# Threading the first mean aggregation of a two-layer graph network through the build of its adjacency matrix

## The chip, the cores and the metric

One core of one Trainium2 chip. The metric is device microseconds of one execution of the whole program. The kernel before takes 1552.0 us (median of three runs, 1551.83 to 1553.9).

## What is computed

A graph with 3125 nodes of 128 features and 103125 typed edges (4 types), sorted by target, goes through two pre-normed residual layers. With `h = relu(layernorm(x))`:

```python
def _sage_conv(x, src, dst, W_l, b_l, W_r):
    agg = segment_sum(x[src], dst); cnt = segment_sum(ones, dst)
    mean = agg / maximum(cnt, 1.0)[:, None]
    out = mean @ W_l.T + b_l + x @ W_r.T
    return out / maximum(sqrt(sum(out * out, axis=-1)), 1e-12)
# layer 0: sage_conv, relu, batch norm (gamma, beta), sage_conv; added to x
# layer 1: three steps of
t = einsum('nd,kod->kno', h, W_et) + b_et[:, None, :]
a = segment_sum(t[etypes, src], dst)
h = gru_cell(a, h)
# then gate(h, features) * (h @ j_w.T + j_b); added to x
```

Both segment sums are done as matrix products with a dense matrix of edge counts.

## The kernel before, in words

**Stages.** Nodes are taken in 25 tiles of 128 (the last with 53). (1) A histogram finds where each target's edges begin, and indirect DMAs on GpSimd's queue fetch up to 64 edge slots for every target (`slots`). The slots are turned and unpacked into keys in three rounds (`CHUNKS`). (2) The *build* makes, for every tile of 128 targets, a count of edges from every source and type, and an untyped count. (3) The *first aggregation* multiplies the normed features with the untyped counts, in 7 chunks of 512 targets (the last with 53), and computes the first convolution. (4) The *second aggregation* does so for the second convolution and makes the layer norm of layer 1 beside it. (5) Three message steps of 25 tiles each multiply by the typed counts, which are read back from DRAM, and do the recurrent cell. (6) The output gate.

**The build, per tile.** VectorE's `tile_hots` (L1011) writes one-hot codes: 8 instructions at L1024, 5 at L1030, 7 at L1036, into one of two buffers, so it may start tile j when TensorE is through with tile j-2. TensorE's `build` (L382) makes two targets with one matmul of 128x125 (L390), 64 matmuls a tile, in groups of 8. A group fills two of the eight PSUM banks, so four groups are in flight; before group g it waits until group g-4 is out (`free_banks`, L377). ScalarE's `evict` (L683) copies the 100 typed columns of each pair, 128x800 a group, into the staging half `blk[:, j % 2]` (L694), and the untyped 128x200 of each fourth group (L692). VectorE's `all_out` (L998, instruction L1003) takes the untyped 128x200 of the other three, straight to where the aggregation reads them (`au16`), threaded into the one-hots of the next tile. SyncE's `store(j)` (L262) writes each tile's 1600 KB to `adj` in DRAM; ScalarE waits for a staging half to be stored two tiles later.

**Beside the build.** GpSimd normalises the features when the slots are free (L332 to L339: 25 scale-and-shift instructions, a relu, a 16-bit copy `hi0` and the rest `lo0`). SyncE, between the stores of tiles 7 and 8, writes the reciprocal degrees to DRAM (L271) and reads them back broadcast to all lanes as `invb` and `anyb` (L275).

**The aggregations.** TensorE's loop does for chunk g two 512-column products for each of 25 source tiles (L511 and L512, high and low half of the features). `steps_beside(g)` (L463) says at which source tile the smaller steps of the chunks before are put: `turn_in`, `project` (L433), `squares` (L447), `turn_out`, `turn_norm`. On VectorE each chunk has `mean` (L1088), `normed` (L1104: maximum L1109, reciprocal L1112, product L1114 or L1117, and in the first aggregation the batch-norm statistics L1124), `low_half` (L1129) or `add_norm` (L1137), and, in the first aggregation, `look` (L1078): 25 instructions in all that OR the untyped counts together to find a count over 15, 4 or 5 a chunk. Whether one is found decides, after the flags of L1182 to L1187, if the general kernel is run instead.

**Message steps.** SyncE loads a tile of `adj` (12800 bytes a lane); TensorE does 50 products a tile (L551), whose moving operand `a4[:, q, :, 0:few]` (L549) is 512 bytes in one run. The order of work is written out by hand on every engine; each queue runs in order.

Of the kernel before, what the change touches and what calls it, by code (L numbers as in the profile page):

```python
# [7 lines left out]
P = 128  # L8
# [70 lines left out]
TG8 = PAIRS // GP  # L79
# [5 lines left out]
FEW_G = -(-FEW // (2 * GP))  # L85
GROUPS = (Q - 1) * TG8 + FEW_G
# [10 lines left out]
def dense_kernel(nc, x, src_r, dst_r, typ_r, weights, biases, b_et, consts, out, redo):  # L97


    with ExitStack() as ctx:  # L100
        def sb(name, shape, dt=F32):
            return ctx.enter_context(nc.sbuf_tensor("d_" + name, shape, dt))

        adj = nc.dram_tensor("adj", [Q, P, K * Q * P], U8, kind="Internal").ap()
# [25 lines left out]
        au = by_tile.bitcast(F8).rearrange("p j (q n) -> p j q n", q=Q)  # L130
        au16 = by_tile.bitcast(U16).rearrange("p j (q n) -> p j q n", q=Q)
# [9 lines left out]
        blk = sb("blk", [P, 4, Q * P * K], U8)  # L141
        stage16 = blk[:, :, :].bitcast(U16).rearrange("p s (x n) -> p s x n", n=PAIRS)
        blkf = blk[:, :, :].rearrange("p a n -> p (a n)").bitcast(F32)
        hT = blkf[:, 0:NP]
        half_words = lambda base, i: base[:, i * (NP // 2):(i + 1) * (NP // 2)].bitcast(F16).rearrange("p (q f) -> p q f", q=Q)
        hi1, lo1 = (half_words(blkf[:, NP:2 * NP], i) for i in range(2))
        invb = blkf[:, 2 * NP:3 * NP]
        anyb = blkf[:, 3 * NP:4 * NP]
        hi0, lo0 = (half_words(flat_x, i) for i in range(2))
        hi, lo = (half_words(flat_rows, i) for i in range(2))  # L150
# [4 lines left out]
        dstr, dstn, order = (anyb[:, i * KW:(i + 1) * KW].bitcast(I32) for i in range(3))  # L155
        HS = HB * GR
        lowi, highi, hight = (blkf[:, 3 * KW + i * SAMPLES:3 * KW + (i + 1) * SAMPLES].bitcast(I32) for i in range(3))
        low16, high16 = (blkf[:, 4 * KW + i * HS // 2:4 * KW + (i + 1) * HS // 2].bitcast(F16) for i in range(2))
# [34 lines left out]
        AW = K * Q * P  # L193
        atile = [wide[:, 8 * NP + i * AW:8 * NP + (i + 1) * AW] for i in range(4)]
# [9 lines left out]
        fresh = meanT[0][:, 0:P]  # L204
        gate_of = (sums[0], sums[1])
# [5 lines left out]
            slots_mine slots_as_f kt_psum kt_copied slots_free inv_made inv_written inv_read atl_made bet_zero  # L211
            bet_in c4_psum c4_copied oh_ready ps_ready typed_out all_out tile_stored0 tile_stored1 dve_step pool_step
# [14 lines left out]
        groups_of = lambda j: TG8 if j < Q - 1 else FEW_G  # L227


        act_takes = lambda g: g % 4 == 3  # L230
        dve_groups = lambda g: g - g // 4
# [7 lines left out]
        def _(sp):  # L239
# [22 lines left out]
            def store(j):  # L262

                sp.wait_ge(s["typed_out"], j * TG8 + groups_of(j))
                sp.dma_start(adj[j], blk[:, j % 2]).then_inc(s["tile_stored%d" % (j % 2)], 16)

            for j in range(8):
                store(j)
            sp.wait_ge(s["inv_made"], 1)
            for i in range(2):  # L270
                sp.dma_start(inv_dram[i].rearrange("m r h -> r m h"), inv_any[:, i, :].rearrange("r (m h) -> r m h", h=2))\  # L271
                  .then_inc(s["inv_written"], 16)
            sp.wait_ge(s["inv_written"], 32)
            for i, dst in enumerate((invb, anyb)):
                sp.dma_start(dst, inv_dram[i].rearrange("m r h -> (m r h)")[0:NP].partition_broadcast(P))\  # L275
                  .then_inc(s["inv_read"], 16)
            for j in range(8, Q):
                store(j)
# [9 lines left out]
            def load(c, i):  # L288
                sp.dma_start(atile[i], adj[bass.ds(c, 1)].rearrange("o p n -> (o p) n"))\
                  .then_inc(s["a_loaded%d" % i], 16)  # L290
# [24 lines left out]
        def _(pool):  # L315
# [15 lines left out]
            for q in range(Q):  # L331
                ins = pool.tensor_scalar(rows[:, q, :], xr[:, q, :], rstd[:, q:q + 1], shift[:, q:q + 1], ALU.mult, ALU.add)  # L332
# [1537 lines left out]
```

## Time and profile before

| | |
|---|---|
| median of the runs | 1552.0 us |
| the profiled execution, its own time | 1552.58 us |
| its span, first to last instruction | 1550.8 us |
| TensorE busy | 1329.2 us (86%) |
| VectorE busy | 587.6 us (38%) |
| ScalarE busy | 372.4 us (24%) |
| GpSimd busy | 72.2 us (5%) |
| mean granted TensorE clock | 0.943 |

How to read it: times in the rows are us from the start of the span; "x" is the number of instructions in a group; what stands in brackets or after the second bar is the idle time of the engine before the instructions, and what ended it. An instruction's duration includes its own latency, so two that follow each other overlap by some 0.1 to 0.2 us; in the chain of waits each piece is counted up to the start of the next. PE is TensorE, DVE VectorE, ACT ScalarE, POOL GpSimd, SP SyncE; a q behind the name is the engine's own queue. The granted clock is a share of 2.4 GHz, and 0.50 is the lower of its two levels.

### The profile page before, as it was taken

Reading aid. Unit: us, or ns where it says so; the run is one execution under the profiler, and the core shown is the slowest. Engines: PE = TensorE matmul, PEld = TensorE weight load, DVE = VectorE, ACT = ScalarE, POOL = GpSimd, SP = SyncE. Lnnn points to the kernel's source line nnn. Section 1 sums busy time; section 2 is a strip of 40 time slices with the busy share of each in tenths; the row PEclk is TensorE's granted clock in tenths of the full one; section 3 lists DMA queues with packets and bytes.
Section 4 is the critical chain, followed back from the end, with each engine's and each line's share of the span. In section 5 each row is a group of like instructions: output and inputs, shape, how many; then the busy total and the mean of one; then the engine's idle time right before and its main releaser. Section 6 shows DMA issues by size and latency. Waiting matters only on the chain.

```text
span 1550.8 us, 21351 instructions
## 1 busy us (share of the span) xinstructions
PE 1329.2 (86%) x8007; PEld 779.2 (50%) x8007; DVE 587.6 (38%) x1683; ACT 372.4 (24%) x761; POOL 72.2 (5%) x61
## 2 busy tenths in 40 slices
PE   1233556699998899999999999999998999999996
PEld 1233445444444455555555655555555555555553
DVE  5899879858666211111111111111112111111113
ACT  0333778812133311111111111111112111111111
POOL 3509000000000000000000000000000000000000
PEclk9866879999999699999999999999999999999997
DMA  6122565500101333333331233333333333333301
GB/s 214 56 85 86 189 257 234 249 7 1 42 1 41 129 128 127 127 127 127 127 124 36 102 123 124 124 127 127 127 127 127 127 127 127 127 124 121 118 18 43
DMA packets 25713, 176.48 MB, mean 114 GB/s; under 512 B 5883, under 2 KB 9250, under 8 KB 12738
## 3 DMA queue, kind: packets, MB, share of 16 engines
q1 hardware_dynamic: 24834, 175.01, 29.7%
q0 software_dynamic: 832, 0.85, 0.3%
q8 instruction: 28, 0.46, 0.1%
q14 instruction: 19, 0.16, 0.0%
HBM read 129.92 MB, written 45.93 MB: 113 GB/s over the span
## 4 chain that ended last, share of the span: by engine, by line
PE 76%; DVE 16%; ACT 3%; DMA 3%; issue 1%; SPq 1%; DVEq 0%; ACTq 0%
PE banks L551 51%; PE banks L566 4%; PE banks L511 4%; PE banks L512 4%; DVE d_work L1024 4%; DVE d_work L1030 3%; PE banks L574 2%; PE banks L575 2%; DVE d_wide L1003 2%; DVE d_work L1036 1%; ACT d_blk L694 1%; PE banks L577 1%; PE banks L576 1%; DMA adj<-d_blk 1%; DMA d_inv_dram<-d_inv_any 1%
## 5 line engine op out<-in xcount | busy, mean ns | idle before, releaser
L551 PE MATMUL banks<-d_wide,d_rows 128*128 128x512 fp8e4 (+1 forms) x3750 | 819.2, 376 | 0.9 <-ACT d_wide L762 0.9
L551 PEld LDWEIGHTS banks<-d_wide,d_rows 128*128 128x128 f16 x3750 | 369.3, 99 | 395.2 <-issue 1.1
L390 PE MATMUL banks<-d_work 128*128 128x125 fp8e5 x1568 | 121.6, 244 | 134.3 <-DVE d_wide L1003 86.2
L1219 DVE SCALAR_TENSOR_TENSOR d_work<-banks,d_bias,d_work 128x128 f32<-128x128 f32 (+1 forms) x75 | 26.1, 348 | 497.8 <-ACT d_work L820 497.8
L390 PEld LDWEIGHTS banks<-d_work 128*128 128x128 fp8e5 x1568 | 108.0, 111 | 148.2 <-issue 65.9
L694 ACT ACTIVATE d_blk<-banks 128x800 uint16<-128x800 f32 x196 | 155.3, 860 | 98.4 <-PE banks L390 82.4
L819 ACT ACTIVATE d_work<-banks,d_brz 128x128 f32<-128x128 f32 (+1 forms) x75 | 27.4, 365 | 533.8 <-PE banks L577 533.8
L1211 DVE SCALAR_TENSOR_TENSOR d_blk<-banks,d_blk 128x128 f32 x72 | 21.0, 291 | 236.4 <-ACT d_blk L808 236.4
L566 PE MATMUL banks<-d_wide,d_w 128*128 128x128 f32 (+1 forms) x600 | 80.5, 278 | 0.0
L808 ACT ACTIVATE d_blk<-banks 128x128 f32 x72 | 19.9, 277 | 248.5 <-PE banks L559 248.5
L1024 DVE SCALAR_TENSOR_TENSOR d_work<-d_wide 128x256 int32<-128x256 bf16 x200 | 78.8, 449 | 0.2
L566 PEld LDWEIGHTS banks<-d_wide,d_w 128*128 128x128 f32 x600 | 74.3, 194 | 5.7
L574 PE MATMUL banks<-d_work,d_w 128*128 128x128 f32 (+1 forms) x300 | 59.6, 281 | 5.3 <-DVE d_work L1217 5.3
L1030 DVE SCALAR_TENSOR_TENSOR d_work<-d_wide 128x320 int32<-128x320 bf16 x125 | 62.3, 543 | 0.0
L511 PE MATMUL banks<-d_wide,d_xr 128*128 128x512 fp8e4 (+1 forms) x175 | 59.7, 358 | 2.1 <-ACT d_blk L694 2.1
L511 PE MATMUL banks<-d_wide,d_blk 128*128 128x512 fp8e4 (+1 forms) x175 | 60.3, 359 | 0.5 <-DVE d_blk L1133 0.5
L574 PEld LDWEIGHTS banks<-d_work,d_w 128*128 128x128 f32 x300 | 52.4, 196 | 16.4 <-DVE d_work L1217 6.0
L512 PE MATMUL banks<-d_wide,d_blk 128*128 128x512 fp8e4 (+1 forms) x175 | 60.1, 359 | 0.0
L512 PE MATMUL banks<-d_wide,d_xr 128*128 128x512 fp8e4 (+1 forms) x175 | 59.5, 357 | 0.0
L575 PE MATMUL banks<-d_blk,d_w 128*128 (+2 forms) x300 | 59.5, 281 | 0.0
L1003 DVE TENSOR_SCALAR d_wide<-banks 128x200 uint16<-128x200 f32 x147 | 51.4, 349 | 16.5 <-ACT d_blk L694 16.5
L575 PEld LDWEIGHTS banks<-d_blk,d_w 128*128 128x128 f32 x300 | 47.0, 198 | 0.0
(194 smaller groups left out, 1021.6 us busy)
## 6 DMA issues: line engine op xcount, KB each, us to landing
d_wide<-adj SPq DMA_DIRECT2D x73, 1600.0 KB, 6.8
adj<-d_blk SPq DMA_DIRECT2D x25, 1600.0 KB, 5.3
shifted<-d_blk SPq DMA_DIRECT2D x8, 408.0 KB, 4.3
d_blk<-d_inv_dram SPq DMA_DIRECT2D x2, 1600.0 KB, 8.9
out<-d_xr SPq DMA_DIRECT2D x6, 256.0 KB
d_w<-weights SPq DMA_DIRECT2D x1, 1088.0 KB
d_blk<-dst_r SPq DMA_DIRECT2D x2, 408.0 KB, 4.7
d_rows<-shifted,d_row_at POOLq DMA_INDIRECT x26, 2.6
```

Of the source, the lines that this page charges most:

```text
L390: ins = pe.matmul(B[:, 2 * (g % 4) + i // 4, (i % 4) * HQ:(i % 4 + 1) * HQ], oh_low[:, buf, n, :], oh_high[:, buf, n, 0:HQ], start=True, s ...
L511: pe.matmul(got, high[:, q, :], edges, start=q == 0, stop=False)
L512: ins = pe.matmul(got, low[:, q, :], edges, start=False, stop=q == Q - 1)
L551: ins = pe.matmul(B[:, bank, 0:K * few], part[:, q, :], a4[:, q, :, 0:few], start=q == 0 and part is hi, stop=q == last_q and part is lo)
L566: ins = pe.matmul(B[:, 7, 0:few], w[:, WET + k, :], sums[bank][:, k * few:(k + 1) * few], start=k == 0, stop=k == K - 1)
L574: pe.matmul(B[:, 3, m * P:m * P + few], w[:, WIH + m, :], aT[:, 0:few], start=True, stop=False)
L575: pe.matmul(B[:, 3, m * P:m * P + few], w[:, WHH + m, :], hT[:, at], start=False, stop=True)
L694: act.activation(stage16[:, j % 2, :, at].rearrange("p x (h i) -> p x h i", h=2), made[:, 0:K * Q], ACT.Copy, scale=64.0).then_inc(s["type ...
L819: act.activation(rT[:, 0:few], B[:, 3, 0:few], ACT.Sigmoid, bias=brz[:, 0:1]).then_inc(s["sig_done"], 1)
L1003: dve.tensor_scalar(au16[:, j, :, at].rearrange("p q (h i) -> p q h i", h=2), made[:, K * Q:HQ], 64.0, None, ALU.mult).then_inc(s["all_out ...
L1024: dve.scalar_tensor_tensor(out=low_r[:, b, i], in0=lows[:, j], scalar=float(LREP * i), in1=bits(w_low, j).unsqueeze(2).to_broadcast([P, PA ...
L1030: dve.scalar_tensor_tensor(out=q_r[:, b, i], in0=qs[:, j], scalar=float(QREP * i), in1=bits(w_typ, j).unsqueeze(2).to_broadcast([P, PAIRS, ...
```

## The change

- **One eviction.** A group's 125 columns of each pair (typed and untyped, 128x1000) leave PSUM in one instruction, into one of three staging blocks of 64 targets (a *unit*; 49 units of 4 groups, 196 groups as before). ScalarE does all groups but 9, which VectorE does (`on_dve`: the second group of units 14, 18, ..., 46). `all_out` is gone.
- **Stores.** SyncE stores each unit twice: the untyped quarter to where the aggregation reads it (SBUF to SBUF, 1600 bytes a lane), and the typed part to `adj`. `adj` now has two halves of 64 targets a tile.
- **PSUM.** Three groups are in flight (banks 0 to 5). Bank 6 takes the products of chunks 0 to 4; bank 7 the turned slots, the turned inputs and the small steps of chunks 0 to 3.
- **The first aggregation in the build.** From group 57 on, TensorE puts two products behind each group: 25 groups in 32 make a chunk, chunks 0 to 3 wholly and 11 of 25 source tiles of chunk 4. `project`, `squares`, `turn_out` of these chunks are put behind groups, and ScalarE's and VectorE's parts of them between their own instructions.
- **First norm.** The features are normed by ScalarE (25 instructions of 128x128 and one 128x3200 copy, behind units 8 to 12), and `lo0` is made by VectorE after tile 7. GpSimd computes none of it.
- **Degrees.** They go out and back on GpSimd's queue: `invb` as soon as it is written, `anyb` when all units are stored.
- **Weights.** 4 of 17 matrices are loaded at the start, the others after chunk 3's norm; their place holds the small tiles of chunks 0 to 3.
- **Flags.** The 25 `look` instructions move to the second aggregation: 7 before `normed(7)`, 9 each after `mean(8)` and `mean(9)`; the flags and the comparisons of L1193 to chunks 11 and 12.
- **Message steps.** The moving operand is read as 4 x 2 runs of 64 bytes.

The core of the diff (declarations and unchanged arithmetic left out):

```diff
...
+HP = PAIRS // 2
+GU = HP // GP
+UNITS = -(-N // (2 * HP))
+GROUPS = UNITS * GU
+SLOT_BANKS = 3
+STAGES = 3
...
+FIRST = 57
+PER = 32
+IN_BUILD = (GROUPS - FIRST) // PER
+LN_AT = 8
+LOW_AT = 7
+FLAG_AT = 2 * NS - 3
...
-            sp.dma_start(w[:, :, :], weights).then_inc(s["loaded"], 16)
+            sp.dma_start(w[:, 0:4, :], weights[:, 0:4, :]).then_inc(s["loaded"], 16)
...
+            for u in range(UNITS):
+                sp.wait_ge(s["act_out"], by_act((u + 1) * GU))
+                if by_dve((u + 1) * GU):
+                    sp.wait_ge(s["dve_out"], by_dve((u + 1) * GU))
+                b = u % STAGES
+                sp.dma_start(by_unit[:, u], staged[:, b, K * UB:]).then_inc(s["unit_stored%d" % b], 16)
+                sp.dma_start(adj[u // 2, :, u % 2], staged[:, b, 0:K * UB]).then_inc(s["unit_stored%d" % b], 16)
+            sp.wait_ge(s["sg_done"], IN_BUILD)
+            sp.dma_start(w[:, 4:NW, :], weights[:, 4:NW, :]).then_inc(s["w_in"], 16)
...
+            pool.wait_ge(s["inv_made"], 1)
+            for i in range(2):
+                pool.dma_start(inv_dram[i].rearrange("m r h -> r m h"), inv_any[:, i, :].rearrange("r (m h) -> r m h", h=2))\
+                    .then_inc(s["inv_written"], 16)
+            pool.wait_ge(s["inv_written"], 32)
+            nodes = lambda i: inv_dram[i].rearrange("m r h -> (m r h)")[0:NP].partition_broadcast(P)
+            pool.dma_start(invb, nodes(0)).then_inc(s["inv_in"], 16)
...
+            def build(u):
+                j, buf = u // 2, u // 2 % 2
                 pe.wait_ge(s["oh_ready"], j + 1)
+                for g in range(u * GU, (u + 1) * GU):
+                    if g >= SLOT_BANKS:
+                        free_banks(g - SLOT_BANKS)
...
+                    beside(g)
+            def beside(g):
+                if g < FIRST:
+                    return
+                c, o = divmod(g - FIRST, PER)
+                if c == 0 and o % 3 == 0 and o // 3 < NS:
+                    turn_in(o // 3)
+                if o < Q:
+                    products_of(c, o)
+                if o == 29:
+                    project(c, 7)
+                if c and o == 3:
+                    squares(c - 1, 7)
+                if c and o == 18:
+                    turn_out(c - 1, 7)
...
+                a4 = atile[i].bitcast(F8).rearrange("p (h q k d) -> p q k h d", h=2, k=K, q=Q)
+                edges = a4[:, q] if few == P else a4[:, q, :, 0, 0:few]
...
+            def evict(u):
+                if u >= STAGES:
+                    act.wait_ge(s["unit_stored%d" % (u % STAGES)], u // STAGES * 32)
+                for g in range(u * GU, (u + 1) * GU):
+                    if not on_dve(g):
+                        act.wait_ge(s["ps_ready"], g + 1)
+                        act.activation(place(g), made(g), ACT.Copy, scale=64.0).then_inc(s["act_out"], 1)
+                    beside(g)
...
+                c, o = divmod(g - FIRST, PER)
+                if c == 0 and o % 3 == 1 and o // 3 < NS:
+                    turn_in(o // 3)
+                if o == 30:
+                    square(c)
+                if c and o == 9:
+                    root(c - 1)
+                if c and o == 19:
+                    turn_out(c - 1)
...
+            TILE0 = FIRST // (2 * GU)
+            def chunk_mean(j):
+                c, o = divmod(j - TILE0 - 4, PER // (2 * GU))
+                if o == 0 and in_build(c) and c >= 0:
+                    if c == 0:
+                        dve.wait_ge(s["inv_in"], 16)
+                    mean(c)
+            def chunk_rest(j):
+                c, o = divmod(j - TILE0 - 5, PER // (2 * GU))
+                if o == 0 and in_build(c) and c >= 0:
+                    greatest(c)
+                if o == 1 and in_build(c) and c >= 0:
+                    normed(c)
+                if o == 2 and in_build(c) and c >= 0:
+                    low_half(c)
...
+                if j == LOW_AT:
+                    dve.wait_ge(s["hi_ready"], 1)
+                    dve.tensor_tensor(half_flat(lo0), flat_rows, half_flat(hi0), ALU.subtract).then_inc(s["lo_ready"], 1)
...
             mean(NS)
+            for x in range(7):
+                look(x)
             normed(NS)
...
             for g in range(NS + 2, 2 * NS):
                 mean(g - 1)
+                if g < FLAG_AT:
+                    for x in range(7 + 9 * (g - NS - 2), 16 + 9 * (g - NS - 2)):
+                        look(x)
+                if g == FLAG_AT:
+                    found()
```

## Rows read from the trace of the kernel before

**Rows 1.** Busy time by stretch: PE, PEld, DVE, ACT, POOL (instructions), granted clock, DMA share, GB/s.
```profile
187.00:203.00 16.00, 0.91 (x17) 0.77 (x15) 1.68 (x6) 1.42 (x2) 0.00 (x0) 0.63 0.99 370
203.00:306.00 103.00, 64.87 (x896) 57.41 (x896) 100.53 (x360) 92.13 (x144) 0.00 (x0) 0.91 0.55 228
306.00:393.00 87.00, 84.43 (x374) 40.13 (x374) 57.95 (x71) 15.67 (x26) 0.00 (x0) 0.98 0.05 22
```
**Rows 2.** TensorE in order of time: groups of tiles 23 and 24, and the first product.
```profile
294.97 1.93 PE L390 MATMUL banks<-d_work 128*128 128x125 fp8e5 x32 [1.61 <-DVE d_work L1036]
...
302.25 1.93 PE L390 MATMUL banks<-d_work 128*128 128x125 fp8e5 x32 [1.61 <-DVE d_work L1036]
306.28 0.39 PE L511 MATMUL banks<-d_wide,d_xr 128*128 128x512 fp8e4 x1 [2.09 <-ACT d_blk L694]
```
**Rows 3.** Chain of waits, tiles 7 to 11: start, length, what.
```profile
159.01 0.28 DVE d_wide L1003
...
167.11 0.23 ACT d_wide L692
167.34 2.92 ACT d_blk L694 x4
...
172.10 14.24 DMA d_inv_dram<-d_inv_any
...
187.20 14.36 DMA adj<-d_blk
```
**Rows 4.** VectorE in order of time: first one-hots of tile 4, and two of tile 6.
```profile
118.08 2.36 DVE L1024 SCALAR_TENSOR_TENSOR d_work<-d_wide 128x256 int32<-128x256 bf16 x6
...
135.92 8.34 DVE L1024 SCALAR_TENSOR_TENSOR d_work<-d_wide 128x256 int32<-128x256 bf16 x2
```
**Rows 5.** GpSimd in order of time, first norm.
```profile
135.54 8.34 POOL L335 TENSOR_SCALAR d_rows<-d_rows 128x3200 f32<-128x3200 f32 x1
```
**Rows 6.** Chain of waits, the loads at the start.
```profile
26.00 7.30 DMA d_bias<-biases
```
**Rows 7.** ScalarE by line, whole span.
```profile
L730 ACT ACTIVATE d_work<-d_xr,d_shift,d_rstd 128x128 f32<-128x128 f32 x25 | 10.4, 482 | 3.1 <-DVE d_shift L949 3.1
L744 ACT ACTIVATE d_work<-banks,d_bias 128x512 f32<-128x512 f32 (+1 forms) x14 | 8.9, 635 | 47.7 <-PE banks L444 47.7
```
**Rows 8.** VectorE by line, first aggregation (306 to 393 us).
```profile
L1083 DVE TENSOR_TENSOR d_work<-d_work,d_wide 128x800 int32<-128x800 int32 x23 | 22.8, 990 | 0.6
L1112 DVE RECIPROCAL d_work<-d_work 128x512 f32<-128x512 f32 x5 | 16.8, 3353 | 3.5 <-ACT d_work L750 3.5
L1124 DVE BATCH_NORM_STATS2 d_st<-d_blk 128x6 f32<-128x125 f32 x20 | 4.3, 278 | 0.2
```
**Rows 9.** Chain of waits, end of the first aggregation: project(5) starts at 393.37.
```profile
384.62 0.86 PE banks L450 x2
...
389.80 0.44 PE banks L413 x4
...
393.37 1.10 PE banks L443 x2
```
**Rows 10.** TensorE in order of time, chunk 0: products over four runs of 128 bytes.
```profile
310.56 0.38 PE L511 MATMUL banks<-d_wide,d_xr 128*128 128x512 fp8e4 x1
...
318.98 0.38 PE L512 MATMUL banks<-d_wide,d_xr 128*128 128x512 fp8e4 x1
```
**Rows 11.** VectorE in order of time: one round of the second aggregation.
```profile
430.88 0.67 DVE L1095 SCALAR_TENSOR_TENSOR d_work<-banks,d_blk 128x512 f32<-128x512 f32 x1
...
439.24 0.69 DVE L1109 TENSOR_SCALAR d_work<-banks 128x512 f32<-128x512 f32 x1 [1.07 <-PE banks L450]
...
444.85 0.69 DVE L1095 SCALAR_TENSOR_TENSOR d_work<-banks,d_blk 128x512 f32<-128x512 f32 x1 [0.15 <-PE banks L512]
```
**Rows 12.** TensorE in order of time, message step: products over one run of 512 bytes.
```profile
599.70 5.78 PE L551 MATMUL banks<-d_wide,d_rows 128*128 128x512 fp8e4 x26
605.31 0.27 PE L559 MATMUL banks<-d_con,d_work 128*128 128x128 f32 x1
```

More of the change, by code:

```diff
@@ L605, in _ @@
             last_q = Q - 1
+            pe.wait_ge(s["w_in"], 16)
             pe.wait_ge(s["ln_lo"], NS - 1)
@@ new lines, in evict, with first_rows @@
+            def evict(u):
[6 more added lines that the diff above has]
+                    beside(g)
+            def first_rows(a, b):
+                for q in range(a, b):
+                    ins = act.activation(rows[:, q, :], xr[:, q, :], ACT.Relu, bias=shift[:, q:q + 1], scale=rstd[:, q:q + 1])
+                ins.then_inc(s["rows_ready"], 1)
@@ new lines, in greatest, with normed @@
+            def greatest(g):
+                z = SIZES[g % NS]
+                bank, dst = (7, root_b) if in_build(g) else (3, rT)
+                dve.wait_ge(s["sg_ssq"], g + 1)
+                dve.tensor_single_scalar(dst[:, 0:z], B[:, bank, 0:z], 1e-24, ALU.max).then_inc(s["sg_max"], 1)
+            def normed(g):
+                n, c = divmod(g, NS)
+                z = SIZES[c]
+                at = slice(c * SC, c * SC + z)
+                if not in_build(g):
+                    greatest(g)
+                root, inverse, kept = (root_b, root_b, out_b) if in_build(g) else (nT, zT, aT)
+                dve.wait_ge(s["sg_std"], g + 1)
+                dve.wait_ge(s["sg_out"], g + 1)
+                link(dve.reciprocal(inverse[:, 0:z], root[:, 0:z]))
+                if n == 0:
+                    ins = dve.scalar_tensor_tensor(out=hT[:, at], in0=kept[:, 0:z], scalar=0.0, in1=inverse[:, 0:z],
+                                                   op0=ALU.max, op1=ALU.mult)
+                else:
+                    ins = dve.tensor_tensor(hT[:, at], kept[:, 0:z], inverse[:, 0:z], ALU.mult)
+                ins.then_inc(s["sg_done"], 1)
+                if n == 0:
+                    dve.wait_ge(s["sg_done"], g + 1)
+                    for q in range(Q):
+                        if c * SC < (q + 1) * (N // Q) <= c * SC + z:
+                            ins = dve.bn_stats(st6[:, q, :], hT[:, q * (N // Q):(q + 1) * (N // Q)])
+                    link(ins)
@@ L1015, in tile_hots @@
                 if j >= 2:
-                    dve.wait_ge(s["ps_ready"], (j - 1) * TG8)
-                left = [g for g in range((j - 1) * TG8, j * TG8) if j and not act_takes(g)]
-                def turn():
-                    if left:
-                        all_out(j - 1, left.pop(0))
+                    dve.wait_ge(s["ps_ready"], (j - 1) * 2 * GU)
                 for i in range(HL // LREP):
```

495 lines of the change are left out of this document (237 added, 258 removed).

## Prediction

> **What bounds the kernel now.** The busy time by stretch comes first. From 203 to 306 us, twelve and a half tiles of the build, VectorE works 100.5 of 103 us, ScalarE 92.1, TensorE 64.9; from 306 to 393 us, the first aggregation, TensorE works 84.4 of 87 and ScalarE 15.7 [rows 1]. Two stages lie one behind the other, each bound by an engine that has room in the other; the change puts them together. Next the order of time: tile 24's groups start 7.28 us after tile 23's, behind VectorE's last one-hot, and the products start at 306.28 [rows 2]. The chain of waits shows two stalls in the build. Two one-hots of tile 6 take 8.34 us where six of tile 4 take 2.36, and end with GpSimd's relu, which starts 0.4 us before them [rows 4, 5]: 7.6 us lost on these two, and GpSimd's next passes follow. And a store waits until the degrees are out and back: 14.24 us, then 14.36 us until it has landed itself [rows 3], in which no engine computes for most of 16 us [rows 1].
>
> **The sum** is made against the profiled execution (1552.58 us, span 1550.8), 0.6 above the median.
>
> *To tile 4 (now at 118.1 [rows 4]).* The first loads are a piece of the chain [rows 6]; 13 of 17 matrices fewer are 832 KB, at 370 GB/s [rows 1] 2.2 us. Tile 2's one-hots lose five untyped evictions of 0.28 us [rows 3], 1.4. Twice the chain goes through eight evictions of ScalarE, whose length changes: 0.73 us for 800 columns and 0.23 for 200 [rows 3] give 0.83 ns a column and 0.90 us for 1000, so 7.2 for eight where it is now 6.3 plus waits for the slow first matmuls: +1.1 in both. Tile 4 starts at 115.6.
>
> *Groups 32 to 56.* VectorE needs 7.28 - 6 x 0.28 = 5.6 us a tile without `all_out` [rows 2, 3] and no longer sets the pace; GpSimd's stall goes, since it computes nothing here. ScalarE does: 25 x 0.90 = 22.5, first norm 10.5 (25 instructions of some 0.42, 0.48 less overlap [rows 7]), its copy of 3200 columns 2.7 (0.83 ns a column). First eviction of tile 4 at 115.6 + 5.6 + 0.7 = 121.9; group 57 at 157.6. `lo0` (3.4 to 4.3 us on VectorE by 512 columns in 0.69 [rows 11]) lies beside groups 52 to 56 (4.5 us); were it late, the first product would be, and all PE has queued.
>
> *A round of 32 groups, one chunk.* ScalarE: 30 x 0.90, and square, copy, root, turn of 0.6 each [rows 7]: 29.4. TensorE at full clock: 32 x 0.48 (1.93 / 4 [rows 2]), 50 products of 0.216 (39 in 8.42 us [rows 10]), project 1.7, squares 0.9, turn 0.4 (by [rows 9]): 29.2. VectorE: 4 x 5.6, reciprocal 3.35, four statistics 0.9 [rows 8], four passes of 0.69 [rows 11], two evictions of 1000 columns, no row: above 0.28 and below 1.35 (0.69 x 1000 / 512), taken as 1.2: 31.8. Three nearly equal engines with three groups in flight don't overlap wholly: in the 25 groups with products TensorE needs 0.91 a group to ScalarE's 0.90, 24.1 with squares and turn; in the other seven ScalarE sets 7.5. That is 31.6. And where VectorE has `normed` (3.35 + 0.69 + 0.9 = 4.9) and an eviction beside its one-hots, 11.7 us against a tile of 8 with one tile of lead, TensorE waits for the next codes; I put that at 2.5 us. So 34 a round. 139 groups at 34 / 32, less 2.5 for the first round, are 145; the seven `turn_in` add 3.4. **Last eviction at 306.0; now the first product waits for it until 306.3 [rows 2].** What the stalls and VectorE's evictions took is spent on the products.
>
> *To project(5).* 28 products of chunk 4 are left (6.0), then chunk 5 with project(4), squares(4) and turn_out(3), 13.8. VectorE: squares(4) end at 14.4, `normed(4)` 6.3, `low_half` and `mean(5)` 1.4: 22.1 behind the last eviction, where it is now 87.1 (306.3 to 393.4 [rows 2, 9]). **-65.0.** What follows, up to the second aggregation, is the same work. `anyb` and 832 KB of weights (2.5 MB, some 7 us at 370 GB/s) have 40 us of cover; without it they would cost their length.
>
> *Second aggregation.* VectorE's round goes from 430.88 to 444.85, 14.0 us with 1.07 idle for TensorE [rows 11], against TensorE's 10.8 for 50 products, 2.6 for project and squares and 0.9 for two turns, 14.3 [rows 9, 10]. Nine looks of 0.99 + 0.02 [rows 8] make two rounds 22.0, for add_norm and normed are behind them and TensorE's turn_out waits for normed: 2 x 7.8 = 15.6. The flags and comparisons, put at two looks' length each, move from rounds 7 and 8 to 11 and 12, which cancels but for 0.5. The seven looks lie in the wait for squares(7). **+16** (12 if the looks partly cover VectorE's waits for ScalarE in the round, 19 if they cover nothing, the 1.07 neither).
>
> *Message steps.* A moving operand in four runs of 128 bytes takes 0.216 us [rows 10], in one run of 512 bytes 5.61 / 26 = 0.216 [rows 12]: eight runs of 64 are taken as free.
>
> *Stores.* 1000 KB a unit, 2 MB in 8.5 us, is 240 GB/s to the 228 now [rows 1]; a staging block has two units, 8 us, to land. Free, if nothing is in the way.
>
> Sum: -0.3 - 65.0 + 16 = -49.3: 1503.3 against the profiled execution's own time, 1502.7 against the median, rounded to 1502.
>
> The degrees on GpSimd's queue I put at nothing: VectorE asks for `invb` some 65 us after they are made, and 28.6 us [rows 3] is what they took with a store. The Trainium skill ("DMA: Bandwidth & Descriptors", Issuing engines are not separate DMA queues) says that transfers of all queues run on the same 16 engines and that another issuing engine saves issue time only. By that rule the stores would still be delayed; it gives a rival below.
>
> **Rivals.**
> *Engines overlap better* (0.18): the build ends with ScalarE's own sum: 121.9 + 155 x 0.90 + 13.2 + 3.4 + 4 x 2.4 = 287.6, 18.5 less: 1484. For it: 3 groups in flight; against: the serial `normed` tile.
> *The round is longer* (0.17): TensorE's clock. It was granted 0.91 at 63% busy and 0.98 at 97% [rows 1]. If it stays at 0.91, TensorE's part is 32 and a round 37; with waits in each other's way 40: 139 / 32 x 6 = +26, 1529.
> *The store queue stalls still* (0.08): the engines are at 0.99 of their time while degrees and store land [rows 1]. If the units wait for the 28.6 us as now, less 8 of slack, +20: 1523. For it, the rule just named; against it, the queues can take turns, and then 1.6 MB more cost 4 us that the slack takes.
> *Slower than before* (0.05): the runs of 64 bytes. 3750 message products follow each other without a gap; 49 us are gone from 13 ns apiece on. A product takes 2.5 ns more than its 512 columns at 2.4 GHz (213.3); were that the price of starting a run that the four runs happened to hide, eight would cost 17.5 more: +66, 1569. Against it: four runs cost nothing over one [rows 10, 12]. The skill ("SBUF — State Buffer", note on cachelines in Door 1) has lines of 16 bytes with full bandwidth from two accesses to a line on; by that a run of 64 costs nothing, and no row here has one.
> *Nothing gained* (0.02): the products in TensorE's queue hold the groups up by all they save, a round of 46: within 0.2%.
>
> **How the numbers follow.** The forecast as summed, with 32 to 36 a round and 12 to 19 for the looks, 1490 to 1516: 0.50. Chance of faster by over 0.2% (3 us, what a measurement here can tell from no change): 0.50 + 0.18 + 0.17 + 0.08 = 0.93; same 0.02; slower 0.05. The range reaches to the faster and the longer build, 1482 to 1529; what is left out is the slow case, the null, and the tails.
>
> **What would show it.** Right: groups and products alternate from some 157 us; last eviction at 300 to 312; project(5) 22 us behind it; clock near 1.00 from 160 us on; TensorE idle some 8 us each in chunks 9 and 10, released by `normed`, which comes behind nine looks; no wait of ScalarE for a unit's store. Wrong: a last eviction beyond 325, ScalarE waiting for DMAs, a clock under 0.9 in the build, or message products over 0.22 us apart, which alone could bring it above 1552.

## The result, and the profile after

The changed kernel takes 1511.03 us (median of four runs, 1510.43 to 1511.89) beside 1552.83 of the kernel before (with a fourth run beside the three of 1552.0; 1551.83 to 1553.9): a ratio of 0.9731, with a 95% interval of 0.9714 to 0.9748. The forecast was 1502, the range 1482 to 1529. The profiled execution took 1511.89 us with a span of 1510.1; the one of before 1552.58 and 1550.8. So 40.7 us are gone where 49.3 were forecast, and this section looks for the 8.6 between them.

**The build and the first aggregation are one stage now.** Busy time by stretch of the kernel after (columns as in [rows 1]):

```profile
187.00:203.00 16.00, 15.04 (x159) 10.39 (x160) 13.89 (x46) 15.15 (x19) 0.00 (x0) 1.00 0.67 265
160.00:300.00 140.00, 125.44 (x1342) 89.22 (x1341) 127.03 (x374) 124.77 (x147) 0.00 (x0) 0.97 0.63 249
330.00:487.00 157.00, 121.47 (x541) 57.09 (x539) 103.16 (x181) 41.70 (x90) 0.20 (x1) 0.84 0.06 16
```

The first line is the stretch in which almost nothing computed before [rows 1]; now TensorE and ScalarE work 94 and 95% of it. In the second all three engines are at 89 to 91% of 140 us at once, where in [rows 1] VectorE alone was at 98% and TensorE at 63%, and the granted clock is 0.97. The third, the second aggregation, is the one that got worse: TensorE at 77% and a clock of 0.84.

TensorE in order of time, kernel after, where the first products come behind their groups:

```profile
159.29 0.63 PE L466 MATMUL banks<-d_wide,d_xr 128*128 128x512 fp8e4 x1
...
160.15 0.64 PE L405 MATMUL banks<-d_work 128*128 128x125 fp8e5 x8
160.62 0.38 PE L466 MATMUL banks<-d_wide,d_xr 128*128 128x512 fp8e4 x1
```

The first product is at 159.29, not at 306.28 [rows 2]. From there project(0) to project(3) start at 187.40, 221.69, 255.90 and 289.40: rounds of 34.3, 34.2 and 33.5. ScalarE's last eviction and the chain of waits around project(5), kernel after:

```profile
304.04 1.03 ACT L741 ACTIVATE d_blk<-banks 128x1000 uint16<-128x1000 f32 x1
```
```profile
325.32 2.10 issue
327.42 2.01 PE banks L490 x2
```

The build ends at 305.1 and project(5) starts 22.3 us later, at 327.4, where it was at 393.4 [rows 9]: 66.0 us earlier. Behind that point 25 us of the 66.0 are given back. TensorE's waits from 160 to 300 us (waited for: us in all, times, longest) show what is left in the round:

```profile
PE banks L405 <- DVE d_blk L1082: 8.1, 3, 2.7
PE banks L405 <- ACT d_blk L741: 6.4, 14, 1.0
```

L1082 is VectorE's eviction, L741 ScalarE's. No engine waits for a store. The three waits of 2.7 us are one in each round, where VectorE has `normed` ahead of an eviction in its queue. VectorE and TensorE in order of time at the first of them, kernel after:

```profile
203.56 3.35 DVE L1136 RECIPROCAL d_wide<-d_wide 128x512 f32<-128x512 f32 x1
...
210.59 1.20 DVE L1082 TENSOR_SCALAR d_blk<-banks 128x1000 uint16<-128x1000 f32 x1
```
```profile
211.93 1.00 PE L405 MATMUL banks<-d_work 128*128 128x125 fp8e5 x8 [2.72 <-DVE d_blk L1082]
212.72 0.63 PE L466 MATMUL banks<-d_wide,d_xr 128*128 128x512 fp8e4 x1
```

A group's eight matmuls take 1.00 us behind this wait, and 0.60 without one. The three rounds by themselves (columns as above):

```profile
187.40:221.70 34.30, 30.13 (x320) 21.32 (x317) 31.53 (x91) 29.66 (x35) 0.00 (x0) 0.95 0.61 241
221.70:255.90 34.20, 30.03 (x319) 21.29 (x317) 31.78 (x92) 29.59 (x35) 0.00 (x0) 0.95 0.61 241
255.90:289.40 33.50, 28.96 (x320) 20.33 (x317) 31.55 (x92) 29.43 (x35) 0.00 (x0) 1.00 0.62 246
```

Each round has its 2.7 us wait; behind two of them the granted clock falls for a while (mean 0.95), and these two rounds are 0.7 to 0.8 us longer than the third, which had 1.00 throughout.

**What is given back.** The times at which VectorE starts the mean of a chunk mark the rounds of the second aggregation. From mean(8) to mean(12) it is 430.88 to 487.57 before, four rounds of 14.2 on average, and 365.65 to 448.66 after: rounds of 24.9, 25.9, 16.3 and 16.0. That is 83.0 for 56.7, 26.3 us more. Nothing else behind project(5) differs by much: from there to the first message product it is 133.6 us before and 159.8 after, 26.2 more. VectorE in the first long round, kernel after:

```profile
365.65 0.69 DVE L1112 SCALAR_TENSOR_TENSOR d_work<-banks,d_blk 128x512 f32<-128x512 f32 x1
...
367.04 9.19 DVE L1097 TENSOR_TENSOR d_work<-d_work,d_wide 128x800 int32<-128x800 int32 x9
376.26 0.69 DVE L1247 TENSOR_TENSOR d_xr<-d_xr,banks 128x512 f32<-128x512 f32 x1
...
384.20 0.69 DVE L1125 TENSOR_SCALAR d_work<-banks 128x512 f32<-128x512 f32 x1 [2.01 <-PE banks L500]
...
390.54 0.69 DVE L1112 SCALAR_TENSOR_TENSOR d_work<-banks,d_blk 128x512 f32<-128x512 f32 x1 [0.87 <-PE banks L467]
```

ScalarE at the same time:

```profile
378.50 0.21 ACT L791 ACTIVATE d_rstd<-d_mv 128x4 f32<-128x4 f32 x1 [16.88 <-DVE d_mv L1017]
379.15 1.65 ACT L797 ACTIVATE d_work<-d_xr,d_shift,d_rstd 128x128 f32<-128x128 f32 x4 [0.45 <-DVE d_shift L1025]
380.83 0.63 ACT L801 ACTIVATE d_blk<-d_work 128x512 f16<-128x512 f32 x1
381.37 0.67 ACT L813 ACTIVATE d_work<-banks,d_bias 128x512 f32<-128x512 f32 x1
```

And TensorE:

```profile
372.26 1.02 PE L491 MATMUL banks<-d_blk,d_w 128*128 128x512 f32 x2
...
375.49 0.38 PE L467 MATMUL banks<-d_wide,d_rows 128*128 128x512 fp8e4 x1
382.09 2.07 PE L500 MATMUL banks<-d_work,d_ones 128*128 128x512 f32 x2 [6.21 <-ACT d_work L813]
383.95 0.63 PE L466 MATMUL banks<-d_wide,d_rows 128*128 128x512 fp8e4 x1
384.38 0.63 PE L467 MATMUL banks<-d_wide,d_rows 128*128 128x512 fp8e4 x1
```

Read from the bottom up. TensorE's squares (L500) wait 6.21 us for ScalarE's square (L813). That one's input, the product of project (L490, L491), had been ready since 373.3; ScalarE began it at 381.37, because its queue has the norm of another chunk (L791 to L801) ahead of it, and the norm needs VectorE's statistics, which stand behind nine looks (L1097, 9.19 us). While TensorE waits, its clock falls: the squares take 2.07 us, where those at 358.08 took 1.02, and the next products start 0.43 apart instead of 0.216 (mean granted clock from 382 to 386 us: 0.56). The next round has the same, with a wait of 8.30 us. The waits of TensorE from 330 to 487 us, kernel after:

```profile
PE banks L500 <- ACT d_work L813: 19.9, 5, 8.3
PE banks L430 <- DVE d_blk L1141: 6.0, 2, 3.7
```

**The message steps** are untouched by the runs of 64 bytes. TensorE in order of time, kernel after, a run of products in the message stage:

```profile
611.84 5.78 PE L592 MATMUL banks<-d_wide,d_blk 128*128 128x512 fp8e4 x26
617.45 0.27 PE L600 MATMUL banks<-d_con,d_work 128*128 128x128 f32 x1
```

26 products in 5.61 us, 0.216 each, exactly as in [rows 12]; from the first message product (487.2) to the span's end it is 1022.9 us, before 1023.8.

### The profile page after: what moved, and what is told of

Its sections match the earlier page's. It is cut to its first block, busy times and chain, and to the rows that moved or that the text cites. A ratio compares the mean times of both kernels' runs of the same rounds, so it can differ in the third digit from the quotient of the medians.

```text
span 1510.1 us, 21167 instructions
## 1 busy us (share of the span) xinstructions
PE 1325.6 (88%) x8007; PEld 775.0 (51%) x8007; DVE 547.6 (36%) x1546; ACT 392.5 (26%) x729; POOL 41.5 (3%) x37
## 4 chain that ended last, share of the span: by engine, by line
PE 76%; DVE 13%; ACT 7%; issue 2%; SPq 1%; DMA 1%; DVEq 0%; ACTq 0%
PE banks L592 52%; ACT d_blk L741 4%; PE banks L607 4%; PE banks L405 2%; PE banks L615 2%; PE banks L616 2%; PE banks L466 2%; PE banks L467 2%; DVE d_work L1097 2%; DVE d_work L1168 1%; PE banks L618 1%; PE banks L617 1%; PE banks L500 1%; PE banks L566 1%; DVE d_work L1175 1%
## 5 line engine op out<-in xcount | busy, mean ns | idle before, releaser
L592 PE MATMUL banks<-d_wide,d_blk 128*128 128x512 fp8e4 (+1 forms) x3750 | 817.9, 375 | 1.0 <-ACT d_wide L834 1.0
L592 PEld LDWEIGHTS banks<-d_wide,d_blk 128*128 128x128 f16 x3750 | 368.8, 99 | 394.6 <-issue 1.2
L405 PE MATMUL banks<-d_work 128*128 128x125 fp8e5 x1568 | 129.0, 239 | 80.8 <-DVE d_work L1179 51.3
L741 ACT ACTIVATE d_blk<-banks 128x1000 uint16<-128x1000 f32 x187 | 172.8, 1032 | 66.8 <-PE banks L405 66.4
L1323 DVE SCALAR_TENSOR_TENSOR d_blk<-banks,d_blk 128x128 f32 (+1 forms) x75 | 21.9, 292 | 246.1 <-ACT d_blk L884 246.1
L884 ACT ACTIVATE d_blk<-banks 128x128 f32 (+1 forms) x75 | 20.8, 278 | 252.8 <-PE banks L600 252.6
L1168 DVE SCALAR_TENSOR_TENSOR d_work<-d_wide 128x256 int32<-128x256 bf16 x200 | 70.0, 419 | 19.9 <-PE banks L405 19.6
L466 PE MATMUL banks<-d_wide,d_rows 128*128 128x512 fp8e4 (+1 forms) x175 | 62.3, 371 | 0.5 <-DVE d_rows L1157 0.5
L467 PE MATMUL banks<-d_wide,d_rows 128*128 128x512 fp8e4 (+1 forms) x175 | 62.0, 369 | 0.0
L1175 DVE SCALAR_TENSOR_TENSOR d_work<-d_wide 128x320 int32<-128x320 bf16 x125 | 52.4, 487 | 0.0
L890 ACT ACTIVATE d_wide<-banks 128x512 f32<-128x512 f32 (+1 forms) x75 | 43.1, 575 | 6.2 <-PE banks L592 5.7
```

The lines of the kernel that those rows point to most:

```text
L405: ins = pe.matmul(B[:, 2 * (g % SLOT_BANKS) + i // 4, (i % 4) * HQ:(i % 4 + 1) * HQ], oh_low[:, buf, n, :], oh_high[:, buf, n, 0:HQ], star ...
L466: pe.matmul(got, high[:, q, :], edges, start=q == 0, stop=False)
L467: ins = pe.matmul(got, low[:, q, :], edges, start=False, stop=q == Q - 1)
L592: ins = pe.matmul(B[:, bank, 0:K * few], part[:, q, :], edges, start=q == 0 and part is hi, stop=q == last_q and part is lo)
L741: act.activation(place(g), made(g), ACT.Copy, scale=64.0).then_inc(s["act_out"], 1)
L890: act.activation(sums[b][:, 0:K * few], B[:, b, 0:K * few], ACT.Copy, scale=UNSCALE).then_inc(s["s_out"], 1)
```

## The experiments

Kernels whose label begins with b are edits of the kernel before, those with a of the kernel after, those with s of a_spread. All ratios are to the kernel before, run beside them on the same chip (medians 1550.6 to 1551.6).

**What do the looks cost, and by what way?** Four edits of the kernel after, together on one chip. The first leaves the looks out.

```diff
-            for x in range(7):
-                look(x)
+            link(dve.memset(orw, 0))
             normed(NS)
...
-                if g < FLAG_AT:
-                    for x in range(7 + 9 * (g - NS - 2), 16 + 9 * (g - NS - 2)):
-                        look(x)
```

> The changed kernel with its 25 looks left out (the OR of the untyped counts is a zero; the flags are still computed from it). Theory: everything up to mean(7) came 64 us earlier than before, and the first message product only 40 us earlier, so that the looks cost about 25 us: 1511 - 25 = 1486, and rounds 9 and 10 of VectorE are 14 us each. Rival 1 (my forecast's size of the term): they cost 16, the rest of the loss is something else in rounds 9 and 10: 1495. Rival 2: the flags and comparisons in rounds 11 and 12 are a good part of it: still 1490 to 1495, with mean(11) and mean(12) falling further behind.

1489.71 us, ratio 0.9598 (0.9581 to 0.9615): 0.0133 less than the change has, 20.7 us. That lies between the 25 us of the theory and the 16 of the first rival. The rounds from mean(8) on are 15.5, 14.2, 16.3 and 16.0. So nearly all that the first two rounds are too long is the looks' (1.3 us of the first is not), and 2 us in each of the last two rounds are not theirs: those hold the flags and the comparisons. From project(5) to the first message product it is 137.6 us, 4.0 more than before.

The second only swaps two calls in ScalarE's queue.

```diff
+                square(g - 1)
                 if g >= NS + 2:
                     norm(g - 2 - NS)
-                square(g - 1)
                 root(g - 1)
```

> The changed kernel; in the second aggregation ScalarE does square before norm, otherwise as it is. Theory: the looks hold add_norm up, ScalarE waits in norm for it, and square, which is ready 9 us earlier, is queued behind norm, so TensorE waits for it at squares (8.3 us at most in the trace) with half its chunk still to do; with square first, rounds 9 and 10 fall from 24.9 and 25.9 us to VectorE's own sum of 22: 1504. Rival: VectorE's queue alone makes the rounds, and TensorE's wait is only its reflection: 1511 within 1.

1501.85 us, ratio 0.9685 (0.9669 to 0.9702), 0.0046 or 7 us under the change; its profiled execution, the fastest of its four, is 12.3 us shorter than that of the change. ScalarE in order of time, kernel a_square_first:

```profile
368.92 0.69 ACT L813 ACTIVATE d_work<-banks,d_bias 128x512 f32<-128x512 f32 x1 [10.42 <-PE banks L491]
369.51 0.68 ACT L814 ACTIVATE d_work<-banks,d_bias 128x512 f32<-128x512 f32 x1
375.38 0.20 ACT L791 ACTIVATE d_rstd<-d_mv 128x4 f32<-128x4 f32 x1 [5.20 <-DVE d_mv L1017]
```

The square no longer stands behind the norm, and TensorE's wait for it from 330 to 487 us is 0.5 us instead of 19.9. It waits elsewhere instead: 13.5 us in six waits of its turns (L430) for VectorE's `normed` (L1141), 6.0 before this edit. The rounds are 21.8, 21.4, 14.9 and 14.8, in sum 16.2 over those of before. The looks' own length is back to what the prediction gave it, and the last two rounds lost their 2 us as well.

The third puts the looks where VectorE waits anyway: 7 ahead of normed(4), 5 ahead of normed(5), one behind low_half(4), 5 ahead of normed(7), two each in add_norm(0) and add_norm(1) ahead of their wait for `ln_hi`, and the last three one by one. The fourth has both edits.

```diff
             mean(IN_BUILD)
+            looks(0, 7)
             normed(IN_BUILD)
...
             mean(IN_BUILD + 1)
+            looks(7, 12)
             normed(IN_BUILD + 1)
             mean(IN_BUILD + 2)
             low_half(IN_BUILD)
+            looks(12, 13)
...
+                looks(*{0: (18, 20), 1: (21, 23)}.get(c, (0, 0)))
                 dve.wait_ge(s["ln_hi"], c + 1)
```

> The changed kernel with the looks put where VectorE's rows show it idle: 7 behind mean(4), 5 behind mean(5), 1 behind low_half(4), 5 behind mean(7), 2 each in the wait for ScalarE's high half in add_norm(0) and (1), 1 each ahead of normed(8) and (9), 1 ahead of the flags. Theory: only looks outside an idle stretch cost: 1487 to 1490, faster than both. Rival: a look costs its 1 us wherever it stands in a chunk with a late norm (add_norm's and normed's chain): 1500 or more.

> Both of the last two edits. Theory: once the looks are spread, norm is not late and the order of square and norm is worth nothing: within 1.5 us of the spread kernel. Rival: the order is worth something by itself in every round (TensorE waits for square in rounds 8 to 12 too): 3 us or more under the spread kernel.

1491.99 us, ratio 0.9618 (0.9602 to 0.9634), and 1493.95, 0.9633 (0.9617 to 0.9649). Spread, the 25 looks cost 0.0020 or 3 us more than none, with intervals that overlap, in place of the change's 20.7. And with the looks away from it the order of ScalarE's queue is worth nothing that these runs can tell: it only decided how much of VectorE's delay became a stall of TensorE.

**What do the two stalls of the build owe to?** The kernel before gets one part of the change at a time. First the degrees on GpSimd's queue (VectorE's reduction of the order also moves ahead of their reciprocal).

```diff
-            sp.wait_ge(s["inv_made"], 1)
...
+            pool.wait_ge(s["inv_made"], 1)
+            for i in range(2):
+                pool.dma_start(inv_dram[i].rearrange("m r h -> r m h"), inv_any[:, i, :].rearrange("r (m h) -> r m h", h=2))\
+                    .then_inc(s["inv_written"], 16)
+            pool.wait_ge(s["inv_written"], 32)
```

> The kernel before with one part of the change: the degrees go out and back on GpSimd's queue (behind its first norm), both arrays during the build. Theory: the gap of 14.4 us in the build at 187 us goes, nothing takes its place: the ratio falls by 14 us, 1552 to 1538. Rival 1 (all queues share the 16 DMA engines): the stores still wait for the small writes, and half or more of the gap stays: 1545 or above. Rival 2: GpSimd's writing of the transfers holds VectorE's one-hots up, which shows as long L1024 or L1030: gain below 10.

1543.17 us, ratio 0.9943 (0.9927 to 0.9960): 0.0057 or 8.8 us gained, where the theory had 14. Of the 16 us in which almost nothing computed [rows 1], about half stay, which is near its first rival. ScalarE's waits from 118 to 310 us and the chain of waits, kernel b_degrees:

```profile
ACT d_blk L694 <- DMA adj<-d_blk: 7.5, 2, 4.2
```
```profile
164.62 0.74 ACT d_blk L694
165.38 13.86 DMA adj<-d_blk
179.26 0.85 ACT d_blk L694
```

The store has a queue of its own now and still takes 13.86 us to land, as long as behind the degrees (14.36 [rows 3]); only its start moved from 187.20 to 165.38. The two reads of the degrees, 1.6 MB each and 15.1 us to landing, are under way on the other queue. That is the mechanism of the prediction's third rival, in this kernel and not in the change. The Trainium skill ("DMA: Bandwidth & Descriptors", Issuing engines are not separate DMA queues) has the transfers of all queues on the same 16 engines; the trace agrees.

Then the first norm on ScalarE, two instructions behind each of tiles 4 to 16, its copy behind tile 17, and `lo0` on VectorE behind tile 19.

```diff
+                if 4 <= j < 17:
...
+                    for q in range(2 * (j - 4), min(2 * (j - 4) + 2, Q)):
+                        ins = act.activation(rows[:, q, :], xr[:, q, :], ACT.Relu, bias=shift[:, q:q + 1],
+                                             scale=rstd[:, q:q + 1])
```

> The kernel before with one other part: the first norm on ScalarE (two of 25 instructions behind each of tiles 4 to 16, the 3200-column copy behind 17) and lo0 on VectorE after tile 19; GpSimd computes none of it. Theory: the two long waits of VectorE's one-hots in tile 6 (16 us over a tile's 7.3) go, lo0 adds 3.4 to VectorE and ScalarE stays within its 1 us of idle time a tile: 1552 - 16 + 4 = 1540. Rival: ScalarE becomes the bound in tiles 4 to 17 and gives half back: 1546.

1539.55 us, ratio 0.9925 (0.9908 to 0.9941): 0.0075, 11.6 us. VectorE in order of time, kernel b_norm_act, the one-hots of tile 6:

```profile
133.19 2.12 DVE L1025 SCALAR_TENSOR_TENSOR d_work<-d_wide 128x256 int32<-128x256 bf16 x6
...
135.47 0.78 DVE L1025 SCALAR_TENSOR_TENSOR d_work<-d_wide 128x256 int32<-128x256 bf16 x2
```

The two that took 8.34 us beside GpSimd's relu [rows 4, 5] take 0.78 without it.

Last both edits together.

> Both of the last two edits. They remove two separate stalls of the same engine's queue, so the gains add: 1526. With it the rest of the change (threading, one eviction, two stores, looks) is worth 1526 - 1511 = 15 us as it stands, and 34 with the looks spread. Rival: the stalls hide one another (the store's queue catches up in the norm's stall): 1532 or more.

1531.12 us, ratio 0.9865 (0.9849 to 0.9882): 20.9 us, where the two parts alone sum to 20.4. So half of the change's 41.8 us can be had by these two repairs of the build, with the aggregation left where it was. The other half is all that the rest of the change brings as it stands (the threading, with the single eviction, the stores by unit and the moved looks, which were not taken apart), and 0.9865 - 0.9618, some 38 us, what it brings with the looks spread.

**What sets the round of 34 us?** First 23 of the 25 pairs of products of chunks 0 to 3 are taken away, some 10 us of TensorE's a round.

```diff
-                if o < Q:
+                if o < Q and (c == IN_BUILD or o in (0, Q - 1)):
                     products_of(c, o)
```

> The changed kernel with 23 of 25 source tiles left out of the products of chunks 0 to 3 (first and last kept), all else the same, its looks too. A round of 32 groups takes 34.2 us in the changed kernel. Theory (three nearly equal engines that don't overlap wholly): TensorE's part falls by 46 x 0.216 = 9.9 us to 19, and VectorE's own sum remains, 31 us a round: 3 us a round, 1511 - 13 = 1498. Rival 1: TensorE was the bound, ScalarE's 30.5 is next: 3.7 a round, 1495 or below. Rival 2: VectorE's queue (evictions and norm in it) sets the round whatever TensorE does: 1509 or more.

1510.17 us, ratio 0.9737 (0.9721 to 0.9753), the time of the change, as its second rival has it. The projects start at 186.14, 219.28, 252.63 and 285.76: rounds of 33.1 to 33.4, under 1 us shorter on average, though the granted clock fell. Busy time of 160 to 300 us and TensorE's waits in it, kernel a_thin:

```profile
160.00:300.00 140.00, 103.14 (x1189) 78.87 (x1186) 126.39 (x374) 127.48 (x151) 0.00 (x0) 0.93 0.64 253
```
```profile
PE banks L405 <- ACT d_blk L741: 20.0, 51, 1.4
PE banks L405 <- DVE d_blk L1082: 10.5, 4, 3.2
```

TensorE has 22 us less to do and waits instead, while VectorE and ScalarE are as busy as ever. The products are nearly free in this stage; VectorE's queue or ScalarE's sets it. Three edits of a_spread, whose rounds are those of the change (34.3, 34.2), tell which. One gives all evictions to ScalarE; one leaves VectorE those in the tiles in which it has no `normed`; one replaces VectorE's 3.35 us reciprocal in chunks 0 to 3 by a constant, so that the norm is left out there.

```diff
-            return g % GU == 1 and g // GU % 4 == 2 and g // GU >= 12
+            return False
```
```diff
-            return g % GU == 1 and g // GU % 4 == 2 and g // GU >= 12
+            return g % GU == 1 and g // GU % 8 == 6 and g // GU >= 12
```
```diff
-                link(dve.reciprocal(inverse[:, 0:z], root[:, 0:z]))
+                if in_build(g):
+                    link(dve.memset(inverse[:, 0:z], 0.02))
+                else:
+                    link(dve.reciprocal(inverse[:, 0:z], root[:, 0:z]))
```

> The kernel with the looks spread; VectorE's nine evictions go to ScalarE as well. In the changed kernel a round takes 34.2 us, VectorE works 31.0 of it and ScalarE 30.5, TensorE waits 8.1 us in all for three of VectorE's evictions, and with most products left out a round was still 33.1. Theory (VectorE's queue sets the round: it has a lead of one tile, and its waits for it, 2.9 us a round, add to its sum): VectorE falls to 28.8 a round but ScalarE rises to 32.4 and becomes the bound: a round of 33 to 33.5, -3 to -5 us. Rival: ScalarE's sum and its waits add in the same way: a round of 35, +4 us.

> The kernel with the looks spread; of VectorE's nine evictions only those of units 14, 22, 30, 38 and 46 are left, so that none lies in the tile behind a normed, where the trace has TensorE wait 2.7 us for each. Theory: the 8.1 us of those waits go, ScalarE gets four more (+1 a round): -4 to -6 us. Rival: the tile behind normed is late by its codes, not by the eviction: TensorE waits for the one-hots instead, within 1 us.

> The kernel with the looks spread; in chunks 0 to 3 the reciprocal of the norm (3.35 us on VectorE, four times) is replaced by a constant, so the norm is left out there. Theory (VectorE's queue sets the round): a round falls by about 3, three rounds lie in the build and the fourth behind it has slack: -9 us. Rival 1 (ScalarE sets it, 30.5 and waits): -3 us. Rival 2 (the three engines' pace by their interplay, none alone): -5 or so.

1487.25 us (0.9588, 0.9570 to 0.9605), 1486.67 (0.9583, 0.9566 to 0.9600) and 1481.48 (0.9555, 0.9538 to 0.9573). Busy time from 160 to 300 us of the three, in this order:

```profile
160.00:300.00 140.00, 127.38 (x1383) 89.69 (x1381) 118.74 (x367) 136.21 (x161) 0.00 (x0) 1.00 0.65 257
```
```profile
160.00:300.00 140.00, 127.26 (x1387) 90.18 (x1386) 124.47 (x372) 132.62 (x156) 0.00 (x0) 1.00 0.65 256
```
```profile
160.00:300.00 140.00, 131.37 (x1403) 91.80 (x1402) 121.24 (x381) 129.44 (x152) 0.00 (x0) 1.00 0.68 265
```

The rounds (by the first two projects) are 32.0, 31.9 and 30.8 us, all at a granted clock of 1.00. ScalarE works 97% of the time with all evictions, more than in the change, and the round is still 2.3 us shorter: an eviction that stands in VectorE's queue behind `normed` keeps the bank from TensorE, and that costs more than an engine that is full. s_evict_clear moves VectorE's evictions away from `normed` and also halves their number, to one a round; with none at all the gain is no greater, and the wait for L1082 is gone in both. The same number in another place was not tried. Without the reciprocal, VectorE's evictions in place, the same wait goes too. One round of s_no_recip:

```profile
187.50:218.30 30.80, 28.95 (x320) 20.32 (x317) 28.57 (x91) 29.43 (x35) 0.00 (x0) 1.00 0.68 268
```

No engine is full in it; TensorE and ScalarE, at 29.0 and 29.4 us, are 1.4 us or more short of it. TensorE's waits from 160 to 300 us, kernel s_evict_clear:

```profile
PE banks L405 <- ACT d_blk L741: 6.2, 13, 1.0
PE banks L405 <- DVE d_work L1179: 5.1, 3, 1.7
```

The 8.1 us for VectorE's eviction (L1082) are gone and 5.1 us for its one-hots (L1179) have come: VectorE is late in the same tile as before, now with the codes of the next.

**A version that beats both.** ScalarE sets the stretch from 120 to 160 us (34.81 of 40 busy, VectorE 25.60, in a_spread), so s_clear_early has, on top of s_evict_clear, seven evictions of units 8 to 12 on VectorE.

```diff
+            u = g // GU
+            if 8 <= u <= 12:
+                return g % GU == 1 or (g % GU == 3 and u in (9, 11))
+            return g % GU == 1 and u % 8 == 6 and u >= 12
```

> The kernel with the looks spread and VectorE's evictions kept clear of normed, and in units 8 to 12, where ScalarE makes the first norm, seven groups given to VectorE: there ScalarE works without a pause and VectorE has some 4 us idle in 10. Theory: 7 x 0.94 = 6.6 us leave ScalarE's queue before the first product, and VectorE has room for 7 x 1.11: -4 to -6 us against the kernel before this edit, a ratio of 0.9545 to 0.9555 to the kernel it all began with. Rival: what comes before group 57 is set by the features (norm, copy, lo0), not by the evictions: no change, 0.958.

1481.53 us over five runs (1478.38 to 1483.63), ratio 0.9548 (0.9533 to 0.9562): by the ratios 5 us under s_evict_clear, 28 under the change, and 70 under the kernel before. Busy time by stretch, kernel s_clear_early:

```profile
120.00:160.00 40.00, 23.77 (x255) 20.32 (x256) 37.63 (x98) 31.85 (x48) 0.94 (x2) 0.75 0.56 196
```

VectorE is at 37.6 us of 40 here, ScalarE at 31.9, and the last eviction ends at 295.5, 3.5 us earlier than in s_evict_clear and 9.6 earlier than in the change.

## Why the prediction was right, and where it was not

The numbers are those of the profiled executions.

- **To tile 4: -2.5 forecast, -0.5 measured** (115.6; 117.6, before 118.1 [rows 4]). The loads did gain: the codes of tile 1 are begun at 62.32, before at 64.47. Then one of VectorE's casts takes 3.35 us where it took 1.06, and the next step is back at the time of before. Whether this was GpSimd is argued, not tested: its subtraction of the order, which lay at 62.95 before, is now at 65.61. VectorE and GpSimd in order of time, kernel after:

```profile
65.13 3.35 DVE L1060 CAST d_wide<-d_rows 128x640 bf16<-128x640 int32 x1
```
```profile
65.61 1.93 POOL L340 TENSOR_TENSOR d_blk<-d_blk 128x816 int32<-128x816 int32 x1
```

- **Groups 32 to 56: 42 us forecast, 41.7 measured** (group 57 was to start at 157.6; its first product starts at 159.29). ScalarE sets them, as put (s_clear_early takes seven evictions off it, and project(0) starts 3.5 us earlier than in s_evict_clear), and `lo0` is in nobody's way.
- **A round: 34 forecast, 34.3, 34.2 and 33.5 measured.** The engines' own sums came as put: at a clock of 1.00 ScalarE is busy for 29.4 us (forecast 29.4), TensorE for 29.0 (29.2), VectorE for 31.6 (31.8). What stands over them came in other parts. s_no_recip has a round of 30.8, so the engines hold each other up by 1.4 us over ScalarE's sum, where I gave 2.2, as far as one run without the reciprocal tells. The tile with `normed` and an eviction, put at 2.5, costs 33.5 - 30.8 = 2.7 at a clock of 1.00; TensorE waits there for VectorE's eviction, not for the codes. In the rounds in which the clock falls behind that wait it is another 0.7 to 0.8, for which I had no term: the second rival's mechanism, at a fraction of its 3 us. In a_square_first the first two rounds have 1.00 and 33.5 us, the third 0.95 and 34.5. That these parts add up to my 34 within 0.5 us is in part luck. TensorE's 29.2 us hardly mattered, as a_thin shows.
- **Last eviction: 306.0 forecast, 305.1 measured; project(5) 22.1 and 22.3 behind it; -65.3 with the eviction's -0.3, and -66.0.** The stage that was to pay for everything paid.
- **Second aggregation: +16 forecast, +26 measured. This is the term that was mis-sized**, by more than its upper bound of 19, and by more than the 8.6 us that this document looks for. "add_norm and normed are behind them and TensorE's turn_out waits for normed" is what VectorE's queue does. It leaves out ScalarE, where the norm that waits for add_norm stands ahead of a square that needs nothing of it, so that TensorE stood still at the squares with the chunk's other 12 source tiles queued behind. The idle time that was named as a sign, some 8 us in chunks 9 and 10, came (6.2 and 8.3 us), but it ended with ScalarE's square and not with `normed`. a_square_first changes only that order; there TensorE waits most for `normed`, the rounds have the 16.2 us of the forecast, and its 1501.85 us are close to the predicted 1502. The flags and comparisons, which were to cancel, cost 2 us in each of the last two rounds by the same way. Nothing came back for them: before, the round that had them (mean(7) to mean(8), 416.47 to 430.88) took 14.4 us beside 14.0 to 14.2 of the others, since it had no add_norm, and VectorE still waited 3.27 us for squares in it.
- **Stores and degrees: nothing forecast, nothing measured.** A unit's typed store lands in 3.7 us and the untyped one in 2.2. b_degrees shows that this is no merit of the other queue alone: with blocks of a whole tile, two of them, and both degree arrays read at once the store still stalls. The change reads only `invb` then and has a third staging block; which of these saves it, or the earlier time of the read, was not tried.
- **Message steps: free forecast, free measured.** Rows of 64 bytes could have made the change slower, and don't.

## What to carry to other kernels

When work is added to one engine's queue, follow the delay through the next engine's queue too: here the order of two independent calls on ScalarE decided whether nine looks on VectorE cost a round 7 us or 11. Put work that nothing waits for where its engine already waits, in pieces that fit the wait: 25 looks that cost 21 us in blocks of seven and nine cost 3 spread. Where three engines are nearly level, don't let one free a bank from behind its longest piece: here a busier engine with short pieces freed it sooner.

## What the runs showed of the hardware

- With 22 of 125 us of TensorE's work taken out of 140 us (a_thin), the granted clock was 0.93 instead of 0.97, and the round of 34 us lost less than 1.
- Behind two of three waits of 2.7 us TensorE's clock fell, and the rounds with the fall took 34.2 and 34.3 us, the one without 33.5.
- A wait of 6.2 us cost TensorE more than itself: the fp32 matmuls behind it took 2.07 us instead of 1.02, and four products 0.43 apart instead of 0.216, as at 1.2 GHz instead of 2.4. Behind the wait of 8.3 us ten products started 0.43 apart.
- VectorE beside GpSimd: two one-hots took 8.34 us beside the relu of 128x3200 and 0.78 without it. A cast that took 1.06 took 3.35 beside a subtraction of 128x816; that these two belong together was not tried.
- In b_degrees a store of 1.6 MB, 5.2 us to landing in the median of the 15 from 200 to 300 us, took 13.86 us while two reads of 1.6 MB each were under way on another queue.
- A product of 128x512 fp8 takes 0.216 us with its moving operand in one run of 512 bytes a lane, in four of 128 [rows 10, 12] and in eight of 64 (611.84).
- ScalarE's evictions of 128x1000 follow each other 0.91 us apart (eight in 7.37 us at 236.33, the last of them 1.03), VectorE's take 1.19.
